# A two-stage cross-attention: scores of the key rows ahead of theta, x rounded late, adds moved from GpSimd to VectorE

### What is the reference?

```python
# x, ctx: (16, 256, 512) float32; CI = 128, D = 32, N = 512
g     = conv1x1(g_w, g_b, ctx).T                     # (B, N, CI)
theta = conv1x1(theta_w, theta_b, x).T               # (B, N, CI)
phi   = conv1x1(phi_w, phi_b, ctx)                   # (B, CI, N)
y     = ((theta @ phi / N) @ g).T                    # (B, CI, N)
x1    = batch_norm(conv1x1(w_w, w_b, y)) + x         # (B, 256, N)

q = einsum('bcn,dc->bnd', x1, Wq) + bq
k = einsum('bcn,dc->bdn', ctx, Wk) + bk[:, None]
v = einsum('bcn,dc->bdn', ctx, Wv) + bv[:, None]
attn = softmax(einsum('bnd,bdm->bnm', q, k), axis=2)
out  = einsum('bcm,bnm->bcn', v, attn) + x1
```

### What does the change do?

The scores by key rows (`transposed_scores`) stand ahead of theta, and their exponentials ahead of theta's saving. The attention product of the first half starts with three matmuls ahead of the next batch's projection. x of the next batch is rounded on VectorE after the first scaling instead of right after theta. Theta's weights are rounded by ScalarE and their rest is taken by GpSimd, both by VectorE before. The last addition (x1) moves from GpSimd to VectorE. The exponential's table is loaded earlier in slot 0, one more ctx is loaded in slot 0, and the last slot and the end are put in another order.

```diff
@@ sync: loads
+            def load_ctx(n):
+                sp.dma_start(ctx_sb[n.of4()][:], ctx_rows[n.number()]).then_inc(ctx_loaded[n.of4()], 16)
...
             def slot(s):
-                if at_most(s, B - 3):
-                    n = s.plus(2)
-                    sp.dma_start(ctx_sb[n.of4()][:], ctx_rows[n.number()]).then_inc(ctx_loaded[n.of4()], 16)
                 if is_static(s, 0):
+                    load_ctx(s.plus(2))
                     load_x(s.plus(1))
+                    load_ctx(s.plus(3))
+                elif at_most(s, B - 3) and not is_static(s, 1):
+                    load_ctx(s.plus(2))
@@ gpsimd
             split_x(Batch(0, 0))
+            pool.wait_ge(wtheta_h_done, 1)
+            nc.gpsimd.tensor_tensor(wtheta_l[:], wtheta_raw, wtheta_h[:].bitcast(F32), ALU.subtract).then_inc(wtheta_l_done, 1)
             split_low(Batch(0, 1))
             def slot(s):
                 if at_most(s, B - 2):
                     split_x(s.plus(1))
-                if at_least(s, 2):
-                    for c in range(CK):
-                        add_out(s.plus(-2), c)
                 if at_most(s, B - 3):
                     split_low(s.plus(2))
@@ scalar
             nc.scalar.copy(x_h[:], x_sb[0][:]).then_inc(x_h_done, 1)
+            act.wait_ge(pack_b_loaded, 16)
+            nc.scalar.copy(wtheta_h[:], wtheta_raw).then_inc(wtheta_h_done, 1)
...
                 if is_static(s, 0):
                     save_v_high(s, 0)
                     split_high(s.plus(1))
-                    for j in range(1, NT):
-                        save_v_high(s, j)
+                    save_v_high(s, 1)
+                    save_v_high(s, 2)
+                    nc.scalar.activation(exp_warm[:], bn[:, 1, :], ACT.Exp)
+                    save_v_high(s, 3)
                     save_theta_high(s)
                     save_mt(s)
                     save_t1_high(s)
-
-                    nc.scalar.activation(exp_warm[:], bn[:, 1, :], ACT.Exp)
...
                     save_v_high(s, 2)
                     save_v_high(s, 3)
+                    transposed_exponential(c, 0)
+                    save_pt_high(c, 0)
+                    transposed_exponential(c, 1)
                     save_theta_high(s)
-                    transposed_exponential(c, 0)
+                    save_pt_high(c, 1)
+                    save_mt(s)
+                    transposed_exponential(c, 2)
                     if is_static(s, LAST):
...
                     else:
-                        save_pt_high(c, 0)
-                        save_mt(s)
-                        transposed_exponential(c, 1)
-                        save_pt_high(c, 1)
+                        save_pt_high(c, 2)
                         save_v_high(s.plus(1), 0)
                         save_t1_high(s)
-                    transposed_exponential(c, 2)
-                    save_pt_high(c, 2)
-                    transposed_exponential(c, 3)
-                    save_pt_high(c, 3)
+                        transposed_exponential(c, 3)
+                        save_pt_high(c, 3)
@@ vector
-            def split_weights(raw, high, low, done):
-
-                dve.wait_ge(pack_b_loaded, 16)
-                nc.vector.tensor_copy(high[:], raw).then_inc(weights_split, 1)
-                dve.wait_ge(weights_split, done + 1)
-                nc.vector.tensor_tensor(low[:], raw, high[:].bitcast(F32), ALU.subtract).then_inc(weights_split, 1)
...
+            def add_out(b, c):
+                dve.wait_ge(scaled_done, count(b, CK, c + 1))
+                dve.wait_ge(out_free[b.of2()], b.uses2() * (16 * CK))
+                nc.vector.tensor_tensor(out_sb[b.of2()][:, c, :], scaled[:, c, :], x1[b.of4()][:, c, :],
+                                        ALU.add).then_inc(out_saved, 1)
...
                     save_pgv(s, 2)
                     save_pgv(s, 3)
+                    save_pt_low(c, 0)
                     save_theta_low(s)
-                    if at_most(s, B - 2):
-                        split_x_high(s.plus(1))
-                    save_pt_low(c, 0)
+                    save_pt_low(c, 1)
                     if is_static(s, LAST):
...
                     else:
-                        save_pt_low(c, 1)
                         save_pgv(s.plus(1), 0)
                         save_t1_low(s)
-                    save_pt_low(c, 2)
-                    for h in range(CK):
-                        save_x1(s, h)
-                    save_pt_low(c, 3)
-                    row_max(b, range(NT))
-                    scale_out(c, 0)
-                    if is_static(s, LAST):
-                        save_q_low(s)
-                    else:
+                        save_pt_low(c, 2)
+                        for h in range(CK):
+                            save_x1(s, h)
+                        save_pt_low(c, 3)
+                        row_max(b, range(NT))
+                        scale_out(c, 0)
+                        split_x_high(s.plus(1))
                         save_k_low(s)
                         save_q_low(s)
                         if is_static(s, LAST - 1):
                             save_last_k_low()
                         save_pgv(s.plus(1), 1)
+                        add_out(c, 0)
                     row_inverse(b)
                     scale_out(c, 1)
+                    add_out(c, 1)
                     if at_most(s, B - 3):
                         split_high(s.plus(2))
@@ tensor
             def transpose_last_probs():
                 pe.wait_ge(exp_done, B * NT)
                 pe.wait_ge(expt_done, LAST * NT)
-                for j in range(NT):
-                    pe.wait_ge(last_probs_done, j + 1)
-                    for i in range(NT):
+                pe.wait_ge(last_probs_done, NT)
+                for i in range(NT):
+                    for j in range(NT):
                         done = nc.tensor.transpose(pt_bank_last(i)[:, j * P:(j + 1) * P], probs[:, j, i * P:(i + 1) * P], ident)
-                        if j == NT - 1:
-                            done.then_inc(last_pt_ready, 1)
+                    done.then_inc(last_pt_ready, 1)
...
                     project_pgv(s, 2)
                     project_pgv(s, 3)
+                    transposed_scores(c)
                     project_theta(s)
-                    transposed_scores(c)
                     product_mt(s)
+                    attend(c, 0, range(0, 3))
                     if is_static(s, LAST):
                         product_t1(s)
-                        attend(c, 0, range(0, 6))
+                        attend(c, 0, range(3, 6))
+                        scores(b)
                         product_wy(s, 0)
                         product_wy(s, 1)
-                        attend(c, 0, range(6, 9))
-                        scores(b)
-                        attend(c, 0, range(9, 12))
+                        attend(c, 0, range(6, 12))
                         project_q(s)
                         attend(c, 1, range(0, 12))
                     else:
                         project_pgv(s.plus(1), 0)
                         product_t1(s)
-                        attend(c, 0, range(0, 6))
+                        attend(c, 0, range(3, 6))
                         product_wy(s, 0)
                         product_wy(s, 1)
                         attend(c, 0, range(6, 9))
```

More of the change, by code:

```diff
@@ L205, in xattn_kernel @@
         weights_split, ones_filled, ones_stacked = sem("weights_split"), sem("ones_filled"), sem("ones_stacked")
-        ctx_l_part_done = sem("ctx_l_part_done")
+        ctx_l_part_done, wtheta_h_done, wtheta_l_done = sem("ctx_l_part_done"), sem("wtheta_h_done"), sem("wtheta_l_done")
         ctx_h_done, ctx_l_done = sem("ctx_h_done"), sem("ctx_l_done")
@@ L356, in split_x @@
                 nc.gpsimd.tensor_tensor(x_l[:], x_sb[a.of2()][:], x_h[:].bitcast(F32), ALU.subtract).then_inc(x_l_done, 1)
[L358 to L362, removed]
             nc.gpsimd.memset(ones[:], 1.0).then_inc(ones_filled, 1)
@@ L384, in end @@
             def end():
-                for c in range(CK):
-                    add_out(Batch(0, LAST - 1), c)
+                pass
             run_slots(pool, slot, end)
@@ L499, in slot @@
                     save_v_high(s, 3)
+                    transposed_exponential(c, 0)
+                    save_pt_high(c, 0)
+                    transposed_exponential(c, 1)
                     save_theta_high(s)
-                    transposed_exponential(c, 0)
+                    save_pt_high(c, 1)
+                    save_mt(s)
+                    transposed_exponential(c, 2)
                     if is_static(s, LAST):
-                        save_mt(s)
-                        save_pt_high(c, 0)
                         save_t1_high(s)
-                        transposed_exponential(c, 1)
-                        save_pt_high(c, 1)
-                    else:
[L509 to L512, removed]
```

(62 more changed lines are left out.)

### Where does the old version spend its time?

One profiled execution on the slowest core, in us unless ns is written; L12 is line 12 of the kernel. 1 busy time (PEld: TensorE's weight loads), 2 busy tenths in 40 slices (PEclk: granted clock), 3 DMA queues, 4 the chain that ended last, 5 costly groups with the idle time before them and its releaser, 6 DMA issues.

```text
span 349.6 us, 5551 instructions
## 1 busy us (share of the span) xinstructions
PE 319.4 (91%) x1811; PEld 242.3 (69%) x1811; DVE 245.6 (70%) x456; ACT 174.9 (50%) x404; POOL 124.5 (36%) x69
## 2 busy tenths in 40 slices
PE   7677779999999999999999999999999999898796
PEld 3455556777867776886867677786777688675474
DVE  5736557768595977768696776859597776847763
ACT  4331427475453647455354747545364745536740
POOL 2503244171526335171534417152633517120220
PEclk9989999999999999999999999999999999999899
DMA  7303334362443536263444536164344624045212
GB/s 281 139 0 92 106 92 136 105 171 72 129 161 79 148 121 165 89 143 113 118 130 103 161 107 178 61 136 149 81 145 121 165 91 135 3 92 150 56 65 92
DMA packets 33020, 40.92 MB, mean 117 GB/s; under 512 B 7551, under 2 KB 15999, under 8 KB 33006
## 3 DMA queue, kind: packets, MB, share of 16 engines
q1 hardware_dynamic: 32862, 40.74, 40.8%
q10 hardware_dynamic: 144, 0.01, 0.0%
HBM read 28.22 MB, written 12.51 MB: 117 GB/s over the span
## 4 chain that ended last, share of the span: by engine, by line
PE 65%; ACT 14%; issue 9%; DVE 8%; POOL 2%; DMA 1%; DVEq 0%; ACTq 0%
PE ring_ps L853 32%; PE pv_ps L1015 22%; ACT pt_h L450 5%; PE ring_ps L861 5%; ACT pt L446 4%; PE s_ps L959 4%; ACT theta_h L458 2%; DVE phig L658 2%; DVE v_l L659 2%; POOL x_l L356 2%; ACT mt L463 1%; DMA ctx_sb<-ctx_dram 1%; PE ring_ps L923 1%; DVE pt_l L722 1%; DVE shift L635 1%
## 5 line engine op out<-in xcount | busy, mean ns | idle before, releaser
L361 POOL TENSOR_TENSOR out_sb<-scaled,x 128x512 f32<-128x512 f32 x30 | 43.1, 1436 | 157.4 <-DVE scaled L710 157.4
L722 DVE TENSOR_TENSOR pt_l<-pt,pt_h 128x512 fp32r<-128x512 f32 x60 | 60.6, 1013 | 12.1 <-ACT pt_h L450 12.1
L436 ACT ACTIVATE probs<-s_ps,shift 128x512 f32<-128x512 f32 x60 | 41.0, 687 | 49.1 <-DVE shift L635 49.1
L356 POOL TENSOR_TENSOR x_l<-x_sb,x_h 128x1024 fp32r<-128x1024 f32 x16 | 44.0, 2751 | 53.8 <-DVE x_h L563 51.3
L431 ACT CAST v_h<-ring_ps 128x256 fp32r<-128x256 f32 x64 | 23.8, 372 | 74.5 <-PE ring_ps L853 73.6
L1015 PE MATMUL pv_ps<-pt_l,v_h 128*128 128x512 f32 x128 | 52.8, 412 | 8.8 <-DVE pt_l L722 8.8
L1015 PE MATMUL pv_ps<-pt_h,v_h 128*128 128x512 f32 x128 | 55.4, 433 | 1.0 <-ACT pt_h L450 0.6
L1015 PE MATMUL pv_ps<-pt_h,v_l 128*128 128x512 f32 x128 | 51.0, 398 | 0.0
L853 PE MATMUL ring_ps<-pgv_wh,ctx_h 128*128 128x512 f32 x128 | 42.4, 412 | 5.3 <-DVE v_l L659 3.2
L658 DVE TENSOR_TENSOR phig<-ring_ps,pack_a 128x256 f32<-128x256 f32 x64 | 26.8, 419 | 24.6 <-ACT v_h L431 24.6
L853 PE MATMUL ring_ps<-pgv_wl,ctx_h 128*128 128x512 f32 x128 | 40.7, 399 | 0.1
(11 more groups left out here) (101 smaller groups left out, 473.8 us busy)
## 6 DMA issues: line engine op xcount, KB each, us to landing
ctx_sb<-ctx_dram SPq DMA_DIRECT2D x16, 512.0 KB, 5.3
x_sb<-x_dram SPq DMA_DIRECT2D x16, 512.0 KB, 3.5
out_dram<-out_sb SPq DMA_DIRECT2D x32, 256.0 KB, 3.0
kq_st<-kq_dram SPq DMA_DIRECT2D x45, 128.0 KB, 3.1
kq_dram<-kq_parts SPq DMA_DIRECT2D x60, 64.0 KB, 2.1
inv_all<-inv_dram SPq DMA_DIRECT2D x15, 256.0 KB, 4.6
pgv_raw<-w_pgv_dram SPq DMA_DIRECT2D x1, 512.0 KB, 4.8
klast_all<-klast_dram SPq DMA_DIRECT2D x4, 128.0 KB, 2.6
```

What stands on the lines that cost most here:

```text
L356: nc.gpsimd.tensor_tensor(x_l[:], x_sb[a.of2()][:], x_h[:].bitcast(F32), ALU.subtract).then_inc(x_l_done, 1)
L361: nc.gpsimd.tensor_tensor(out_sb[b.of2()][:, c, :], scaled[:, c, :], x1[b.of4()][:, c, :], ALU.add).then_inc(out_saved, 1)
L436: nc.scalar.activation(probs[:, j, :], s_ps[j][:], ACT.Exp, bias=shift[:, j:j + 1].bitcast(F32), accum_out=rowsum[:, j:j + 1]).then_inc(ex ...
L722: nc.vector.tensor_tensor(pt_l[:, i, :], pt[:, i, :], pt_h[:, i, :].bitcast(F32), ALU.subtract).then_inc(ptl_saved, 1)
```

### How fast was the old version?

| what | before |
|---|---|
| median of 3 runs | 351.77 us |
| the profiled execution's own time | 351.41 us |
| span of its trace | 349.6 us |
| TensorE (PE) busy | 319.4 us (91%) |
| VectorE (DVE) busy | 245.6 us (70%) |
| ScalarE (ACT) busy | 174.9 us (50%) |
| GpSimd (POOL) busy | 124.5 us (36%) |
| TensorE busy, 0 to 30 us / 30 to 60 us | 22.90 us / 23.73 us |
| TensorE busy, 100 to 140 us | 38.31 us |
| TensorE busy, 325 to 350 us | 18.89 us |
| all waits of TensorE for pt_l at the attention product | 8.8 us, 13 times |

### What was predicted before the run?

The prediction took TensorE to bound the steady slots. From 351.8 us it took 10.5 for the slots, 6 for the head and 2.5 for the end, giving about 333 us, range 326 to 342.

### Faster or slower?

The kernel now needs 3.3% less time.

The changed kernel takes 340.49 us (median of 4 runs, 338.62 to 341.53) against 351.74 us: a ratio of 0.967, 95% interval 0.9622 to 0.9717. That lies inside the range of 326 to 342 us, near its upper end, and 7.5 us above the time forecast. The profiled execution took 340.77 us, with a span of 339.0 us.

What follows compares the result with a forecast made beforehand.

Steps and rivals of the forecast that it cites:

- The steady slots: Slots between head and end: x_l no longer meets pt_l; net about 0.8 us a slot, 10.5 us over 13 slots.
- the first add meeting the moved x_l: Steady slots: the first of two adds given to VectorE meets the moved x_l and may take about 2 us.
- the removal: Steady slots: x rounded at the slot's other end and key-row scores ahead of theta take away 1.1 us a slot.
- the head: Kernel's start: three TensorE waits go; with the slow-clock matmuls that follow the first, 6 us saved.
- three waits of 2.75, 1.71 and 1.51 us: Head: TensorE held by theta's weights split on VectorE, the exponential's table load and x_l; all three go.
- The end: Kernel's end: earlier scores of the slot before and shorter transposes ahead of the first copy save 2.5 us.
- The shift's transfer: At the end: it should no longer hold TensorE for 1.61 us, as the scores come earlier.
- The slower side: Every slot: adds held up behind x_l delay VectorE, over 2 us a slot, about 360 us; slower chance 0.03.

### Why was the prediction right in direction and 7.5 us short in time?

**Main cause.** The change is faster because GpSimd's subtraction for x_l no longer runs while VectorE makes the second pt_l of a slot. Both read two SBUF tensors. In the kernel before, that pt_l took 2.21 us instead of 0.68, and TensorE, which bounds the steady slots, waited 0.68 us for it and came late to what follows. Holding GpSimd's x_l back until the slot's pt_l were done, with VectorE untouched, took the kernel from 352.43 to 333.37 us and the slot from 19.98 to 18.59 us. In the changed kernel both the late rounding of x and the new order part the two: with x rounded early again it took 339.06 us, and no pt_l was long. The changed kernel's slot is 19.11 us; over the 13 slots from batch 1's to batch 14's q projection it saves 12.16 us, and head and end give back 1.56 us of the profiled span.

The Trainium skill, GPSIMD Engine Reference, section Specifications, says that GpSimd's SBUF interfaces are shared with VectorE, with "contention with DVE instructions in a 2-port perf mode or with two SBUF inputs". For two SBUF inputs the traces agree: 2.21 against 0.68 us, while VectorE's v_l, which has one of its two inputs in PSUM, took 0.41 us beside x_l in the changed kernel. No run here shows in which mode an instruction ran.

**The steady slots: right, 10.5 us forecast, 12.16 measured.** The mechanism was named, and so was its counterpart, the first add meeting the moved x_l (1.35 us, about 2 forecast). But I read the slot as 20.53 us; it was 19.98. And I put the removal at 1.1 us a slot and credited it to the late x and the earlier scores together, where moving x's rounding alone gives 1.38 us (19.98 to 18.60) and a kernel of 334.03 us. The rest of the change takes 0.51 us of that back, where I had put 0.3. The new order leaves fewer matmuls between a projection and the wy product that waits for its saving (three of the attention product instead of six), and the next projection now waits for theta_l. With the old order kept, the adds on VectorE make theta wait, 0.35 us a slot (18.95 us, kernel 334.88 us).

That the sum came so close is in part luck. Both terms of a slot were too small, and their difference came out right (0.87 us measured, 0.8 forecast). And the eleven middle slots gave 9.56 of the 12.16 us; the first of the 13 gave 1.68, and there a wait of 1.58 us for batch 2's x_l went too, which I had not counted.

**The step that failed most: the head, 6 us forecast, nothing measured.** I had added up three waits of 2.75, 1.71 and 1.51 us and the slow matmuls behind the first. The waits were read rightly: theta's weights, the table load and the late x_l hold TensorE no more. The first was the same meeting as in the slots, which I had not seen: beside GpSimd's subtractions VectorE's rounding and rest of theta's weights took 1.34 and 2.46 us and ended 0.14 and 0.28 us behind them. But I added the waits up as if the next one stayed where it was. In the changed kernel x and the next ctx are now rounded ahead of the batch-norm shift, so GpSimd's x_l and ctx_l run beside two tiny VectorE additions with SBUF inputs, which took 1.94 and 2.27 us instead of 0.16. The first wy product waited 3.67 us, and the matmuls after it ran at a granted clock of 0.51. Making the shift at the kernel's start brought the wait to 1.34 us, the clock to 1.00 and the kernel to 335.41 us, 5.1 us less. The head itself gained 3.9 us of this: batch 1's q projection started at 42.04 us, against 45.92 in the changed kernel and 45.86 before the change (44.59 and 46.22 in two other kernels with the old head). So some 3.8 of the 6 us forecast were there to be had. Why the rest did not come was not tested; two waits that are new in the head still stood there, 1.65 us for ww and about 1.1 us for a transfer of k and q.

**The end: 2.5 us forecast, 1.5 us lost.** (In three other kernels with the same end it was 0.5 to 0.8 us, so part of the 1.5 belongs to the one profiled execution.) The shift's transfer did shorten its wait (0.51 us from 1.61). I had not priced ScalarE's new order: the last batch's exponentials (0.7 us each, with a sum read of 0.2) stand between the saves of pt_h that TensorE waits for, so its attention product starved and the clock fell to a mean of 0.74 from 315 to 328 us. With those exponentials behind the saves the kernel took 336.80 us, 3.7 us less, at a clock of 1.00, and the end took 42.2 us instead of 44.67 before the change: the 2.5 us forecast, once this order was out of the way.

**The slower side.** The fear that the adds would throw VectorE back by over 2 us a slot did not come true: they cost 0.35 us a slot with the old order kept, and with the new order the two together cost 0.51 us.

### What carries over to other kernels?

When a VectorE operation on SBUF tensors shows two lengths in a trace, look at what GpSimd does at that moment; moving GpSimd's instruction by a few us, without touching VectorE, can be worth more than a new order of everything. When work is moved earlier, ask which short operations it now runs beside: an addition of 128x2 elements took over 2 us here. Don't add up the waits at the head or the end as independent gains: a wait that goes may uncover the next one, and a long one also costs clock afterwards.

### What did the runs show of the hardware?

- A VectorE operation with two inputs in SBUF that starts while GpSimd is at a subtraction ends only behind that subtraction, however small it is. In the changed kernel's head two 128x2 additions end at 20.30 and 22.60 us; the GpSimd subtractions beside them end at 20.28 and 22.58 us. The pt_l of 2.21 us in the kernel before ended 0.54 us behind its x_l (118.47 and 117.93 us), the changed kernel's first add 0.56 us behind its x_l (105.52 and 104.96 us).
- Who starts first goes through. A pt_l that started 0.17 us ahead of x_l took its 0.68 us, and x_l took 2.77 us instead of 2.41.
- It is not only operations with two inputs: two tensor_scalar operations on SBUF (128x128) took 1.53 us together beside ctx_l in the changed kernel, 0.47 us in the kernel before. Nor is it every operation: beside GpSimd a copy from PSUM took 0.41 us, v_l with one input in PSUM 0.41 us, and a reciprocal of 128x4 elements in SBUF 0.17 us, the same as alone.
- Where TensorE had waited 3.67 us, the next matmuls ran at 1.2 GHz (granted 0.51 from 24 to 29.6 us); where it waited 1.34 us in the same place, at 2.4 GHz. The lower level did not always last equally long: in three other kernels with the same wait (3.65 to 3.67 us) the mean of that stretch was 0.70.
